# Early expert blocks and the first weight split moved; prologue constants, mask passes and unread identity products reordered

**Profiler page.** The page is one execution under the profiler, slowest core; times in us unless marked ns, Lnnn a source line. Parts: engine busy times, 40 slices in busy tenths (PEclk is TensorE's granted clock), DMA queues, the critical chain, the costliest instruction groups (busy, mean ns, idle before and its releaser), DMA issues.

```text
span 587.7 us, 13275 instructions
## 1 busy us (share of the span) xinstructions
PE 523.3 (89%) x3198; PEld 450.5 (77%) x3199; DVE 345.3 (59%) x882; ACT 281.3 (48%) x699; POOL 283.1 (48%) x371
## 2 busy tenths in 40 slices
PE   2578888999999588999999997999999999999990
PEld 1456776887878467788888886788888888988880
DVE  1844888888888366756464357646435534346430
ACT  1167888787878333344443255235335323244320
POOL 4231225556463537467475346756644654336221
PEclk9789999999999669999999999999999999999996
DMA  7891000100001202026313654271262221531101
GB/s 226 235 409 59 20 19 19 37 19 27 27 27 29 35 21 54 11 37 191 81 28 47 187 171 125 73 203 20 40 193 62 36 45 26 145 106 29 25 11 25
DMA packets 29544, 46.67 MB, mean 79 GB/s; under 512 B 10150, under 2 KB 25024, under 8 KB 29248
## 3 DMA queue, kind: packets, MB, share of 16 engines
q1 hardware_dynamic: 17888, 35.78, 18.6%
q0 software_dynamic: 8960, 9.51, 10.2%
q10 hardware_dynamic: 2656, 0.91, 0.7%
HBM read 34.58 MB, written 11.61 MB: 79 GB/s over the span
## 4 chain that ended last, share of the span: by engine, by line
PE 64%; ACT 13%; DVE 6%; DMA 5%; issue 4%; POOL 1%; SPq 0%; ACTq 0%; POOLq 0%; DVEq 0%
PE psum L1383 15%; PE psum L1384 14%; PE psum L1385 14%; ACT p_sb L745 9%; PE psum L1298 6%; DMA w_raw<-in_experts 4%; PE psum L1432 4%; PE psum L1246 4%; PE psum L1241 2%; ACT uT L734 1%; PE psum L1445 1%; ACT qT L710 1%; PE psum L1262 1%; PE psum L1253 1%; ACT rows L739 1%
## 5 line engine op out<-in xcount | busy, mean ns | idle before, releaser
L1383 PE MATMUL psum<-w_hi,tb_hi 128*128 (+1 forms) x288 | 116.8, 405 | 2.7 <-DVE tb_lo L1025 1.7
L1385 PE MATMUL psum<-w_hi,tb_lo 128*128 (+1 forms) x288 | 112.6, 391 | 0.0
L1384 PE MATMUL psum<-w_lo,tb_hi 128*128 (+1 forms) x288 | 112.6, 391 | 0.0
L779 ACT ACTIVATE silu<-psum 128x512 f32<-128x512 f32 x72 | 43.1, 599 | 132.7 <-PE psum L1385 124.9
L1383 PE MATMUL psum<-w_hi,aT_hi 128*128 (+1 forms) x288 | 84.6, 294 | 4.1 <-DVE aT_lo L1036 4.1
L1036 DVE TENSOR_TENSOR aT_lo<-psum,aT_hi 128x512 fp32r<-128x512 f32 x72 | 46.5, 686 | 60.5 <-ACT aT_hi L784 50.8
L1384 PE MATMUL psum<-w_lo,aT_hi 128*128 (+1 forms) x288 | 81.5, 283 | 0.0
L1385 PE MATMUL psum<-w_hi,aT_lo 128*128 (+1 forms) x288 | 81.4, 283 | 0.0
L667 POOL DMA_INDIRECT out_x<-o_sb,add_at x36 | 59.6, 1656 | 34.2 <-POOL add_at L665 31.8
L745 ACT ACTIVATE p_sb<-s_sb,s_negmax 128x77 f32<-128x77 f32 x256 | 65.5, 349 | 1.9 <-DVE s_negmax L953 1.9
L1383 PEld LDWEIGHTS psum<-w_hi,tb_hi 128*128 128x128 f32 x288 | 54.2, 188 | 13.3 <-issue 4.1
(11 more groups left out here) (184 smaller groups left out, 1008.7 us busy)
## 6 DMA issues: line engine op xcount, KB each, us to landing
w_raw<-in_experts SPq DMA_DIRECT2D x24, 768.0 KB
w_raw<-in_experts SPq DMA_DIRECT2D x2, 3072.0 KB, 17.4
z_rows<-zeros SPq DMA_DIRECT2D x1, 2176.0 KB, 8.7
x_sb<-in_x SPq DMA_DIRECT2D x8, 256.0 KB, 5.2
z_rows<-rows SPq DMA_DIRECT2D x16, 128.0 KB
out_x<-x_sb SPq DMA_DIRECT2D x16, 128.0 KB
ceil_f<-in_mask ACTq DMA_DIRECT2D x2, 308.0 KB, 11.5
out_x<-o_sb,add_at POOLq DMA_INDIRECT x36
```

The source lines that it names most:

```text
L779: nc.scalar.activation(silu[:, half, :], bank[half_banks(b, half)[0]], ACT.Silu).then_inc(silu_done, 1)
L1383: nc.tensor.matmul(dst, hi, weights(w_hi, slot, at, cols), start=first, stop=False)
L1384: nc.tensor.matmul(dst, hi, weights(w_lo, slot, at, cols), start=False, stop=False)
L1385: return nc.tensor.matmul(dst, lo, weights(w_hi, slot, at, cols), start=False, stop=last)
```

**Old kernel.**

| what | value |
|---|---|
| median of three runs | 592.94 us (591.68 to 594.7) |
| profiled execution | 589.26 us, span 587.7 us |
| PE busy | 523.3 us (89%) |
| DVE busy | 345.3 us (59%) |
| ACT busy | 281.3 us (48%) |
| POOL busy | 283.1 us (48%) |
| mean granted TensorE clock | 0.965 |

**Computes.**

```python
x = x + xattn(layernorm(x), ctx, mask)      # Q,K,V: (s,256) @ W.T + b, 16 heads of 16
    scores = Q K^T / 4; scores = where(mask == 0, -1e9, scores)
    attn = softmax(scores); out = (attn V) @ Wo.T + bo
x = x + ffn(layernorm(x))
    h = x + layer_norm(x, ln1) @ attn_w.T
    t = layer_norm(h, ln2)                  # 2048 x 256
    top_vals, top_idx = top_k(t @ gate_w.T, 2);  rw = softmax(top_vals)
    for e in range(8):                      # 1024 wide
        oe = (silu(t @ gate_proj[e].T) * (t @ up_proj[e].T)) @ down_proj[e].T
        out += comb[:, e] * oe
    return h + out
```

**Modification.**

- EARLY_TILES goes from 9 to 8. The gathers and first parts of the early blocks move about one step forward, with some of their products regrouped; GpSimd no longer waits for p_done ahead of the gathers. The buffer ze moves up by 1040 columns, and qT and ctx_sb swap places.
- The first expert's weights are split in 12 pieces instead of 4, in steps 4 to 15 on ScalarE and 5 to 16 on VectorE. These pieces stand at another place in the step.
- The loop ends at step 14 on GpSimd, ScalarE, VectorE and TensorE; the later steps are unrolled.
- The tail rank products from tile 12 on wait for both early transposes; the switch of e2 to GpSimd comes at tile 12 instead of 13.
- In VectorE's prologue the constants come ahead of values and keys, the mask passes behind the keys. TensorE no longer waits for the mask passes.
- TensorE forms 40 identity products ahead of the value products, and 14 at step 3. Nothing reads them.

```diff
 SPARE = EXPERTS - 1
-EARLY, EARLY_TILES = 4, 9
+EARLY, EARLY_TILES = 4, 8
 LIST_ROWS = EARLY * P + EXPERTS * TOKENS + SPARE * P
...
 LN1, XT, QK, PV, PROJ, LN2, MIX, LIST, SCATTER = range(9)
-SILU_TILES, LAST_IN_RANKS = 13, 11
+SILU_TILES, LAST_IN_RANKS = 12, 11
+UNROLLED_FROM, FIRST_PIECES = 14, 12
+def in_steps(it, first, last):
+    n = number(it)
+    return not isinstance(n, int) or first <= n < last
...
-def pipeline(eng, body, count, lag, first, unroll=2, begin=0):
-    rounds = (count - first) // unroll
+def pipeline(eng, body, count, lag, first, unroll=2, begin=0, last=None):
+    rounds = ((last or count) - first) // unroll
     for i in range(begin, first):
...
+        ctx_sb = tile_sb("ctx_sb", [P, BATCH, D])
         qT = tile_sb("qT", [P, 2, KD, P])
-        ctx_sb = tile_sb("ctx_sb", [P, BATCH, D])
         tiles_only.close()
...
         aT_lo = sb("aT_lo", [P, 2, IC, P], F32R)
+        sb("up_to_ctx_sb", [P, 1040])
         ze = sb("ze", [P, EARLY, D])
...
-            return r * WCOLS // 4, WCOLS // 4
+            return r * (WCOLS // FIRST_PIECES), WCOLS // FIRST_PIECES
...
             sp.wait_ge(pad_out, 32)
-            pipeline(sp, store, EARLY_TILES + 1, 0, 0)
-            store(Step((EARLY_TILES + 1) // 2, (EARLY_TILES + 1) % 2, 2))
+            pipeline(sp, store, EARLY_TILES + 2, 0, 0)
...
-                if at_step(it, 17):
+                if at_step(it, 16):
                     for par in range(2):
...
                     pool.wait_ge(pad_out, 32)
-                    pool.wait_ge(p_done, PT_ROUNDS * TILES)
                     pool.wait_ge(blk_early, 16 * EARLY)
...
                     gather_early(0)
-                if at_step(it, 18):
+                if at_step(it, 17):
                     gather_early(1)
+                if at_step(it, 19):
+                    pool.wait_ge(s_done, 2 * TILES)
+                    gather_early(2)
                 if at_step(it, 20):
-                    gather_early(2)
-                if at_step(it, 21):
                     gather_early(3)
-            pipeline(pool, tiles, TILES, SCATTER, SCATTER)
+            pipeline(pool, tiles, TILES, SCATTER, SCATTER, last=UNROLLED_FROM)
...
                                              bias=vecs[:, b2_c, k:k + 1], scale=vecs[:, g2_c, k:k + 1]).then_inc(tT_done, 1)
+                if in_steps(it, 4, 4 + FIRST_PIECES):
+                    at, cols = split_columns(number(it) - 4)
+                    act_e.wait_ge(w_in[0], 16)
+                    nc.scalar.activation(weights(w_hi, 0, at, cols), weights(w_raw, 0, at, cols), ACT.Copy).then_inc(hi_first, 1)
                 if within(t5, TILES):
...
                             last.then_inc(p_done, 1)
-                if isinstance(number(it), int) and 4 <= number(it) < 8:
-                    at, cols = split_columns(number(it) - 4)
-                    act_e.wait_ge(w_in[0], 16)
-                    nc.scalar.activation(weights(w_hi, 0, at, cols), weights(w_raw, 0, at, cols), ACT.Copy).then_inc(hi_first, 1)
+                if at_step(it, 17):
+                    tb_out(block_(0))
                 if at_step(it, 18):
-                    tb_out(block_(0))
-                if at_step(it, 19):
                     tb_out(block_(1))
                     silu_out(block_(0), 0)
+                if at_step(it, 19):
                     silu_out(block_(0), 1)
...
                     aT_out(block_(0), 0)
+                    aT_out(block_(0), 1)
                     silu_out(block_(1), 0)
-                if at_step(it, 21):
-                    aT_out(block_(0), 1)
...
-            pipeline(act_e, tiles, TILES, LIST, SCATTER)
+            pipeline(act_e, tiles, TILES, LIST, SCATTER, last=UNROLLED_FROM)
...
+                if in_steps(it, 5, 5 + FIRST_PIECES):
+                    at, cols = split_columns(number(it) - 5)
+                    dve.wait_ge(hi_first, number(it) - 4)
+                    nc.vector.tensor_tensor(weights(w_lo, 0, at, cols), weights(w_raw, 0, at, cols),
+                                            weights(w_hi, 0, at, cols).bitcast(F32), ALU.subtract).then_inc(lo_first, 1)
                 if within(t2, TILES):
...
                     nc.vector.tensor_tensor(weight[:, 1, 1:2], weight[:, 0, 1:2], e2[:, par, :], ALU.mult).then_inc(pair_done, 1)
-                if isinstance(number(it), int) and 5 <= number(it) < 9:
-                    at, cols = split_columns(number(it) - 5)
-                    dve.wait_ge(hi_first, number(it) - 4)
-                    nc.vector.tensor_tensor(weights(w_lo, 0, at, cols), weights(w_raw, 0, at, cols),
-                                            weights(w_hi, 0, at, cols).bitcast(F32), ALU.subtract).then_inc(lo_first, 1)
+                if at_step(it, 18):
+                    tb_pieces(block_(0))
                 if at_step(it, 19):
-                    tb_pieces(block_(0))
+                    tb_pieces(block_(1))
+                    act_out(block_(0), 0)
                 if at_step(it, 20):
-                    act_out(block_(0), 0)
                     act_out(block_(0), 1)
-                    tb_pieces(block_(1))
                 if at_step(it, 21):
...
             dve.wait_ge(consts, CONSTS)
-            dve.wait_ge(v_ps, 1)
-            for b in range(BATCH):
-                nc.vector.tensor_tensor(v_heads[0:KEYS, :, b, 0:HD],
-                                        bank[2 + b][0:KEYS, 0:D].rearrange("p (h d) -> p h d", h=HEADS),
-                                        bv_sb[0:KEYS, :].rearrange("p (h d) -> p h d", h=HEADS), ALU.add).then_inc(v_done, 1)
...
             dve.wait_ge(head_step, 4)
-            dve.wait_ge(k_ps, 1)
-            for m in range(KD):
-                for q in range(HALF_HEADS):
-                    nc.vector.tensor_scalar(k_diag[:, :, m, q, :],
-                                            bank[1][:, m * BATCH * KEYS:(m + 1) * BATCH * KEYS].rearrange("p (b k) -> p b k", b=BATCH),
-                                            vecs[:, bk_c, m:m + 1], head_of[:, q:q + 1], ALU.add, ALU.mult).then_inc(k_done, 1)
-            dve.wait_ge(mask_in, 32)
-            nc.vector.tensor_scalar(ceil_f[:, :, :], mask_i, 0.0, 3e38, ALU.not_equal, ALU.mult).then_inc(ceil_step, 1)
-            dve.wait_ge(ceil_step, 1)
-            nc.vector.tensor_scalar(ceil_f[:, :, :], ceil_f[:, :, :], NEG, None, ALU.add).then_inc(ceil_step, 1)
-            dve.wait_ge(ceil_step, 2)
...
+            dve.wait_ge(v_ps, 1)
+            for b in range(BATCH):
+                nc.vector.tensor_tensor(v_heads[0:KEYS, :, b, 0:HD],
+                                        bank[2 + b][0:KEYS, 0:D].rearrange("p (h d) -> p h d", h=HEADS),
+                                        bv_sb[0:KEYS, :].rearrange("p (h d) -> p h d", h=HEADS), ALU.add).then_inc(v_done, 1)
+            dve.wait_ge(k_ps, 1)
+            for m in range(KD):
+                for q in range(HALF_HEADS):
+                    nc.vector.tensor_scalar(k_diag[:, :, m, q, :],
+                                            bank[1][:, m * BATCH * KEYS:(m + 1) * BATCH * KEYS].rearrange("p (b k) -> p b k", b=BATCH),
+                                            vecs[:, bk_c, m:m + 1], head_of[:, q:q + 1], ALU.add, ALU.mult).then_inc(k_done, 1)
+            dve.wait_ge(mask_in, 32)
+            nc.vector.tensor_scalar(ceil_f[:, :, :], mask_i, 0.0, 3e38, ALU.not_equal, ALU.mult).then_inc(ceil_step, 1)
+            dve.wait_ge(ceil_step, 1)
+            nc.vector.tensor_scalar(ceil_f[:, :, :], ceil_f[:, :, :], NEG, None, ALU.add).then_inc(ceil_step, 1)
+            dve.wait_ge(ceil_step, 2)
...
-            pipeline(dve, tiles, TILES, LIST, SCATTER + 2, begin=QK)
+            pipeline(dve, tiles, TILES, LIST, SCATTER + 2, begin=QK, last=UNROLLED_FROM)
...
+            def keep_busy(products):
+                for _ in range(products):
+                    nc.tensor.matmul(bank[7][:, 0:P], ident[:, :], ident[:, :], start=True, stop=True)
+            keep_busy(40)
             pe.wait_ge(wkv_in, 32)
...
                     last.then_inc(q_ps, 1)
+                if at_step(it, 3):
+                    keep_busy(14)
                 if within(t3, TILES):
...
                         pe.wait_ge(k_done, HEADS)
-                        pe.wait_ge(ceil_step, 2)
                     pe.wait_ge(q_done, KD * (n + 1))
...
                         ranks = bank[6][:, D:D + EXPERTS]
-                        pe.wait_ge(tb_done, KD * min(number(t7) - LAST_IN_RANKS, 2))
+                        pe.wait_ge(tb_done, KD * 2)
                     if at_step(t7, EARLY_TILES):
...
                     transposed(bank[5], z[:, t5[1], :]).then_inc(uT_ps, 1)
-                if at_step(it, 20):
-                    up_(block_(0), 1)
-                if at_step(it, 21):
-                    aT_(block_(0), 1)
                 if within(t6, TILES):
...
+                if at_step(it, 17):
+                    tb_(block_(0))
                 if at_step(it, 18):
```

(22 more changed lines are left out.)

**Effect.** Run time went down by 3.0%.

The changed kernel takes 574.36 us, the median of four runs (573.37 to 575.35); the kernel before takes 592.31 us beside it. The ratio is 0.9702, with a 95% interval of 0.9647 to 0.9757. The forecast was 583 us with a range of 576 to 590, so the direction was right, the gain came out as 17.9 us where 10 were forecast, and the time lies 1.6 us under the range.

What follows compares the result with a forecast made beforehand. A TensorE, ScalarE and VectorE ring bounds the tile phase, then TensorE the expert phase from about 217 us. Tail 10 us saved, split 1 saved, prologue 1 lost: 10 us, so 583 us, range 576 to 590.

Steps and rivals of the forecast that it cites:

- The stall and the cold stretch at the last tiles: Last tiles, GpSimd's wait dropped and block 0's products forward: 3 us off stall, 5 cold stretch, 2 idle filled; 10 saved.
- The split in twelve pieces: First expert's weight split: 1.48 us of ScalarE in four steps partly hidden later, twelve fixed costs added; net 1 us saved.
- The identity products: Prologue, TensorE: forty end near 16 us, keys about 2 us later; fourteen at step 3 give 1 us back on scores.
- the net loss of 1 us: Prologue and second tile: constants' gain, later keys and faster scores together, carried into the sum as 1 us lost.
- The moved constants: Prologue: moving them frees about 1 us of VectorE, a gain eaten by the later keys.
- The rival: Eight early tiles: one block beyond 36 costs about 9.5 us, with weaker tail gain 596 us; slower by over 0.5%: 0.07.

**Why the prediction was right in its direction and too small in its size.**

The main cause of the measured gain is the removed wait of GpSimd for the last exponentials, with the half clock that followed it on TensorE. Taken away alone in the kernel before, it gave 6.2 us (590.56 to 584.35). With GpSimd's first two gathers alone put back behind that wait and a step later, the changed kernel took 585.49 us instead of 574.36, 11.1 us more; that is more than what the wait cost before, as TensorE then stands 5.81 us for the gathered rows, with block 0's transposes moved in front. So the wait alone is worth 6 us, and no more than 11 us together with the rest. The stall and the clock at the last tiles were the prediction's largest term, 10 us, argued for the right reason and a little too small. The time of 574.36 us lies under the range of 576 to 590 because two terms were too small: the last tiles gave 12.35 us for 10, and the split of the weights 3.7 us for 1. Two more steps had the wrong sign and nearly cancelled each other in the first tiles: the unread products, taken as a loss, gained 5.4 us by the medians, and the moved constants, taken as a gain, delayed the values by 2.2 us. The steps one by one:

- *The stall and the cold stretch at the last tiles, 10 us.* The stretch from the last exponentials to the first weighted block shrank from 48.3 to 35.95 us, so 12.35 us. In the kernel before TensorE stood 4.51 us and its granted clock was at half for about 20 us, from 195 to 215 us; neither is left. Two single changes to the kernel before show the parts. Twenty unread products in the stall kept the clock at 1.00 and shortened the stretch by 6.5 us with the stall still there. The wait taken away without moving any product shortened it by 7.1 us, and the clock still fell in the gaps. The change as a whole, without the wait and with block 0's products moved forward, kept the clock at 1.00 from 182 to 238 us. The forward products alone were not tried. The prediction added stall, clock and filling as separate terms. The runs show that they hang together: each part alone gives some 7 us of 12.35, and the wait put back costs 10.3 us of this stretch.
- *The split in twelve pieces, 1 us net.* This term was mis-sized. Over the steps with the old pieces the change gained 4.7 us, and 1.0 us was given back over the later steps, net 3.7 us. The split alone in the kernel before gained 3.4 us over these steps. The prediction thought of the piece's 1.48 us as ScalarE time and let twelve fixed costs eat most of it. But the old piece stood between the exponentials and qT (the transposed queries that the next scores need), so that TensorE's scores waited 1.72 us, where they wait 0.35 us in the changed kernel, and a step took 11.6 to 11.8 us instead of 10.3 to 10.7. The new piece of 0.64 us stands ahead of uT (the transposed norm output), where ScalarE had 0.2 to 0.9 us of idle time. Over five of the later steps it costs 1.0 us, some 0.2 us each. Whether the place or the smaller piece does more was not tried.
- *The identity products, counted as a loss.* This step failed. The prediction said that the forty ahead of the value products would end near 16 us (they ended at 15.1 us) and push the keys back by 2 us, and that the fourteen at the second tile would give 1 us back. Its own terms, 2 us lost there, 1 us gained by the constants and 1 us on the scores, come to nothing, and not to the net loss of 1 us that it carried into its sum. Without both groups of products the kernel took 579.74 us, 5.4 us more, and its first exponentials started at 32.74 us against 32.70: the products delay nothing. What they gave at their own place was the second tile's scores in 2.34 us instead of 4.48 and the third tile's exponentials 2.7 us earlier; the rest lies in later stretches with the same instructions, and its cause stays open. The value products start 3.4 us later behind the forty products but run in 1.89 instead of 3.70 us, and VectorE takes the values up at about the same time, 17.87 us with the products and 17.68 us without.
- *The moved constants, a gain of 1 us.* This failed too, and hid the step above: by luck the prologue's sum came out near the forecast (+0.8 us by the third tile, where +1 was forecast) out of two wrong terms. A 128x8 product of the constants took 2.24 us where its like took 0.17 us before. In the kernel without the unread products it ended at 16.94 us, and GpSimd's addition beside it, which had started first, at 16.92 us. There VectorE took the values up at 17.68 us instead of 15.44 in the kernel before, so 2.2 us later; their trip through memory ended later, and VectorE then waited for them, 1.63 us in that run and 1.41 us in the changed kernel. The first exponentials, at 30.98 us in the kernel before, came at 32.74 and 32.70 us. The Trainium skill, in "SBUF — State Buffer", section "SBUF: two separate sides", states that VectorE and GpSimd share a pair of ports under an exclusive lock, so that a VectorE operation with two inputs in that memory is blocked until a GpSimd operation that reads there and started first has ended. The two rows that end together agree. That the constants' place is the cause is read from the traces; a kernel with only the constants put back was not run.
- *The rival, an extra block for expert 0's rows.* It did not come: both traces show 36 weighted blocks, and the time from the first to the last of them is 337.3 us before and 337.1 us after.

The sum that the traces give is 0.8 - 4.7 + 1.0 - 12.35 - 0.8 = -16.1 us, where 10 us were forecast: the tail's term 2.35 us too small, the split's 2.7 us, and 1 us in the prologue and at the end. The medians add another 1.8 us to that. Not tried alone were the eight early tiles instead of nine, the unrolled steps from 14 on and the changed order at the last tiles; the last two periods of the tile phase are 9.8 us in both traces.

**What to carry to other kernels.**

Price a wait of one engine by what it does to TensorE's clock as well as by its length: here a 4.51 us stall went with about 20 us at the half clock. Look where a helper's piece stands in its engine's program: 1.48 us between two links of a ring lengthened each step by about 1.2 us, while 0.64 us where that engine waited anyway cost about 0.2 us. Whether the smaller size or the place did it, no run here tells. A small operation moved into an idle slot can last as long as the other engine's operation beside it: here 2.24 us instead of 0.17 us.

**What the hardware showed beyond that.**

The costs of the single changes do not add up, and TensorE's clock has a part in it. In the kernel before, the wait alone gave 6.2 us and the split alone 6.0 us. Undone in the changed kernel, the wait cost 11.1 us, the split 7.0 us and the products 5.4 us, 23.5 us together where the whole change gave 17.9. Identical stretches ran at different clocks: the tail at 1.00 in the changed kernel and at 0.68 from 214 to 218 us in the one without the prologue's products, though its instructions there are the same. With the split alone changed in the kernel before, the tail kept its 4.5 us stall and its instructions and was still 2.5 us shorter, with the clock down at other places. In the profiled run with only the gathers put back, the first two starts of exponentials are 10.1 us apart, against 8.8 us in the changed kernel, with no instruction different up to there. The Trainium skill, in "TensorE: Matmul & The Clock Gate", section "What's actually happening", states that the monitor behind the clock runs freely and doesn't start with the kernel, so that the switch falls at another point from run to run. These rows agree. So a part of what each single change moved may be where its gaps happened to fall, and the trace of one run shows one of several such placements: the ten runs of the kernel before with only the stall filled spread over 6.5 us. The median gain of 3.4 us there is about half of the 6.5 us that its profiled tail shows; of the rest, 2.6 us were given back outside the tail in that trace, 2.15 of them behind the first weighted block.
